# Layer-0 attention: keys kept one head per slot in a zero-padded tile, and the small steps of a round placed elsewhere

## The chip, the cores and the metric

The kernel runs on one core of one Trainium2 chip. Time is device time in microseconds for one launch of the whole program, which holds two transformer layers, each of an attention part and a mixture-of-experts part. The engines are named as in the profile: PE (TensorE matmul), PEld (its weight loads), DVE (VectorE), ACT (ScalarE), POOL (GpSimd), SP (the queue that issues DMAs).

## The reference, cut to what matters

Only the first part, the attention of layer 0, is touched. The input is 16 sequences of 512 tokens with 128 features. All of it is fp32.

```
xn = layernorm(x)
h = rmsnorm(xn, norm_w)
q = l2norm((h @ Wq) as 4 heads of 32)
k = l2norm((h @ Wk) as 2 heads of 32, each used by 2 query heads)
v = (h @ Wv) as 2 heads of 32, each used by 2 query heads
attn = softmax(where(causal, q @ k.T * exp(log_temperature), -inf))
x = x + xn + gate * (attn @ v) @ Wo + moe(xn)     # top 2 of 16 experts, chosen by xn @ Wr
```

The kernel computes the router's choice in the same loop as the attention and scatters each token's row to the two experts' regions of a DRAM buffer.

## The kernel before, in words

The loop runs over the 16 sequences, one per round b. In a round, five engines work from programs written out by hand, each in its own fixed order, and hand over through semaphores. There is no scheduler: an instruction that waits holds back all that stands behind it on its engine. The rounds overlap. Round b holds the scores, exponentials and values of sequence b, the transposes of q and k and the router's ranks of sequence b+1, and the projection of sequence b+2.

PE, in round b: `scores(b, u)` for u = 0 to 7 (lines 624 to 636). Unit u takes key tile kt = u // 2 and two of the four heads. Each head has its 32 features on its own 32 partitions of `kT` and `qT`, so the matmul of one head takes 32 of the array's 128 rows (32\*128 in the profile), and the two heads of a unit take different rows. Unit u has 512, 512, 384, 384, 256, 256, 128, 128 query columns. Behind the two heads' matmuls (L632) stand two bf16 matmuls that add the causal mask (L635). `values(b, kt)` (L647) multiplies the exponentials by v and by ones; `x_rows` transposes the normalised input of b+2 (L588, `a_xn`), `project(b+2, t)` (L602) makes q, k, v and router logits for 128 tokens, `q_columns` and `k_columns` transpose q and k of b+1 (L588, `a_qn`, `a_kn`), `ranks` (L610, L611) counts the tokens per expert, `output(b-1)` (L658) applies Wo. The scores have two PSUM buffers, so unit u waits for the exponentials of unit u-2. `x_rows`, `q_columns`, `k_columns` and `output` all write one PSUM tile, `ps_t`, so each waits until the former contents were read: `q_columns(b+1)` waits for `wo_used`, which `add_output` of DVE raises.

ACT: `exps` (L545) for each unit, and between them the copies out of PSUM: `xT_copy` (L511), `prj_copy` (L518), `qT_copy` (L529), `kT_copy` (L533), and `squares` (L523) and `odds` (L538).

DVE: `normalise(b-1)` (L403, L405: reciprocal and product), `statistics(b+3)` (L312, L315), `heads_rows(b+1)` (L344 to L352, waits for the factors of POOL), `add_output(b-1)` (L411), `choose` (L357 to L372), `keep_sum` (L331), `slots` (L378 to L397, waits for the ranks), `normal_rows(b+3)` (L323), `square_sums(b+2)` (L336).

POOL: `scatter(b, 0)`, `norms(b+3)`, `scatter(b, 1)`, `factors(b+2)`. A scatter is four indirect DMAs (L487), the last step of the factors is L479.

SP loads x for b+4 and stores the results of the round; its program is not changed.

Of the kernel before, what the change touches and what calls it, by code (L numbers as in the profile page):

```python
# [7 lines left out]
F32 = mybir.dt.float32  # L8
BF16 = mybir.dt.bfloat16
U32 = mybir.dt.uint32  # L10
ALU = mybir.AluOpType
# [83 lines left out]
def setup(nc, k, i):  # L95

    with ExitStack() as ctx:
# [9 lines left out]
        with nc.Block() as block:  # L108
# [48 lines left out]
            def _(dve):  # L157
                dve.wait_ge(loaded, 8 * 16)
# [38 lines left out]
def layer0_attention(nc, k, x_d, base_d, meta_d, xs_d):  # L197
# [4 lines left out]
    with ExitStack() as ctx:  # L202
# [20 lines left out]
        kT = sb("a_kT", [P, 2, L])  # L223
# [28 lines left out]
        ss_ready, fac_ready, qkv_ready, qn_ready = sem("a_ss_r"), sem("a_fac_r"), sem("a_qkv_r"), sem("a_qn_r")  # L252
# [19 lines left out]
        with nc.Block() as block:  # L272
# [29 lines left out]
            def _(dve):  # L302
# [35 lines left out]
                def heads_rows(b):  # L338
# [7 lines left out]
                                            fac[:, :, 0:H0].unsqueeze(3).to_broadcast([P, NT, H0, DH0]),  # L346
                                            ALU.mult).then_inc(qn_ready, 1)
# [78 lines left out]
                for b in range(NB):  # L426
# [80 lines left out]
            def _(act):  # L507
# [48 lines left out]
                for b in range(NB):  # L556
                    nxt, nxt2 = b + 1 < NB, b + 2 < NB
                    exps(b, 0)
                    exps(b, 1)
                    if nxt2:  # L560
                        xT_copy(b + 2)
                    exps(b, 2)
                    if nxt2:
                        prj_copy(b + 2, 0)
                    exps(b, 3)
                    if nxt2:
                        prj_copy(b + 2, 1)
                    exps(b, 4)
                    if nxt:
                        qT_copy(b + 1)  # L570
                    if nxt2:
                        prj_copy(b + 2, 2)
                    exps(b, 5)
                    if nxt:
                        kT_copy(b + 1)
                        odds(b + 1)
                    if nxt2:
                        prj_copy(b + 2, 3)
                    exps(b, 6)
                    exps(b, 7)  # L580
                    if nxt2:
                        squares(b + 2)

            @block.tensor
            def _(pe):
# [11 lines left out]
                def project(b, t):  # L597
                    pe.wait_ge(xT_sb, b + 1)
                    done(pe, prj_sb, NT * b + t)
                    if t in (0, NT - 1):  # L600
                        done(pe, rank_used, b - 1 if t == 0 or b < 2 else b)
                    nc.tensor.matmul(ps_p[:, 0:PRJ0], xnT[:, t * P:(t + 1) * P], k.w0[:], start=True, stop=True).then_inc(proj_ps, 1)  # L602

                def ranks(b):
# [3 lines left out]
                    pe.wait_ge(prj_sb, NT * 2 if b == 0 else min(NT * b + 2 * NT - 1, NT * NB))  # L608
# [4 lines left out]
                def q_columns(b):  # L613
                    pe.wait_ge(qn_ready, b + 1)
# [4 lines left out]
                def k_columns(b):  # L619
                    pe.wait_ge(qkv_ready, b + 1)  # L620
# [1374 lines left out]
```

## Time and profile before

| | us |
|---|---|
| median of 3 runs | 1692.21 (1688.83 to 1693.6) |
| the profiled execution: its own time | 1692.21 |
| its span, first to last instruction | 1690.5 |
| PE busy | 1500.7 (89%) |
| DVE busy | 1174.4 (69%) |
| ACT busy | 941.4 (56%) |
| POOL busy | 844.9 (50%) |

These shares are over the whole program. The attention of layer 0 takes the first 351 us of it, and its 16 rounds begin where the first 512-column scores of a round start on PE: 42.02, 64.48, 81.76, 99.98, 119.66, 139.14, 161.52, 178.80, 197.64, 220.05, 237.33, 256.07, 275.35, 297.93, 315.21 and 330.39 us. In the timeline, rows of the same instruction that follow one another are merged: "x4" is four of the profile's matmuls, and an fp32 matmul with another matrix counts as two of them, while a transpose counts as one. The time from one row's start to the next row's start is what the step takes on the engine; the ends of matmuls are modelled and overlap what follows.

### The profile page before, as it was taken

The page shows a single profiled execution, that of the slowest core. Times are in us where ns is not written, and L with a number is a line of the kernel's source. Part 1 is how long each engine was busy: PE and PEld are TensorE (multiplying, and loading weights), DVE is VectorE, ACT ScalarE, POOL GpSimd, SP SyncE. Part 2 cuts the span into 40 slices and gives each one's busy share as a digit, 9 for nine tenths or more (in the row PEclk, how much of TensorE's full clock was granted, in tenths as well). Part 3 has the DMA queues.
Part 4 walks back from the last instruction along what each step waited for, and adds up shares of the span by engine and source line. Part 5 has one row for each costly group of instructions (what it writes and reads, how often), then busy time and mean ns, then how long its engine had stood idle before and what let it go on. Part 6 is the DMA issues. An engine that isn't in the chain of part 4 may idle for free. (4 is left out here: it accounts for less than half of the span.)

```text
span 1690.5 us, 29816 instructions
## 1 busy us (share of the span) xinstructions
PE 1500.7 (89%) x9488; PEld 778.3 (46%) x9488; DVE 1174.4 (69%) x3105; ACT 941.4 (56%) x1805; POOL 844.9 (50%) x989
## 2 busy tenths in 40 slices
PE   3999998939996299999999999999999999639996
PEld 1444444429996133333333333333333333129996
DVE  3677777633333478989888898889988999224443
ACT  2555555514442137777777777777777777512221
POOL 4788888806001654556554655556555520104443
PEclk9999999959998559999999999999999999959998
DMA  1111111159998211122212221122211210067771
GB/s 34 50 53 51 58 57 46 52 160 277 300 299 241 68 52 47 55 75 72 62 46 62 76 61 55 56 71 75 64 52 55 67 57 5 26 214 233 237 239 64
DMA packets 141519, 165.75 MB, mean 98 GB/s; under 512 B 28010, under 2 KB 114154, under 8 KB 140138
## 3 DMA queue, kind: packets, MB, share of 16 engines
q1 hardware_dynamic: 86628, 70.75, 14.5%
q10 hardware_dynamic: 40912, 62.62, 12.0%
q0 software_dynamic: 13824, 30.47, 5.9%
q8 instruction: 78, 1.28, 0.3%
q14 instruction: 77, 0.63, 0.1%
HBM read 111.93 MB, written 51.30 MB: 97 GB/s over the span
## 5 line engine op out<-in xcount | busy, mean ns | idle before, releaser
L1529 DVE TENSOR_REDUCE c_mx<-c_ps_mx 128x1 f32<-128x512 f32 x1024 | 648.3, 682 | 86.9 <-PE c_ps_mx L1757 83.5
L1435 ACT ACTIVATE c_pt<-c_ps_e 128x512 f32<-128x512 f32 x1024 | 555.5, 602 | 198.0 <-PE c_ps_e L1729 193.5
L1757 PE MATMUL c_ps_mx<-c_kex,c_qst 72*128 72x512 bf16 x1024 | 399.4, 392 | 17.7 <-DVE c_mx L1529 9.4
L1729 PE MATMUL c_ps_e<-c_qst,c_kex 74*128 74x512 bf16 x1024 | 389.8, 383 | 1.7 <-ACT c_pt L1435 1.6
L1742 PE MATMUL c_ps_v<-c_pt,c_vp 128*32 128x512 f32 x2048 | 274.5, 608 | 1.1 <-ACT c_pt L1435 0.7
L1272 POOL DMA_INDIRECT c_gy<-ys,mt x128 | 124.3, 971 | 276.2 <-DMA mt<-meta 128.0
L1757 PEld LDWEIGHTS c_ps_mx<-c_kex,c_qst 72*128 72x128 bf16 x1024 | 100.9, 99 | 332.0 <-DVE c_mx L1529 230.0
L985 PE MATMUL f_ps_h<-f_xT,f_w 128*128 128x256 f32 x800 | 196.5, 385 | 0.0
L545 ACT ACTIVATE a_pt<-a_ps_s,temp 128x1024 f32<-128x1024 f32 (+3 forms) x128 | 113.1, 885 | 92.8 <-PE a_ps_s L635 90.4
L985 PEld LDWEIGHTS f_ps_h<-f_xT,f_w 128*128 128x128 f32 x800 | 145.4, 194 | 15.4
L487 POOL DMA_INDIRECT xs<-a_xn,a_meta x128 | 133.4, 1042 | 35.1 <-issue 32.6
L995 PEld LDWEIGHTS f_ps_y<-f_w,f_h 128*128 128x128 f32 x1120 | 144.5, 193 | 6.2
L995 PE MATMUL f_ps_y<-f_w,f_h 128*128 128x128 f32 x1120 | 144.7, 275 | 0.0
L938 POOL DMA_INDIRECT out<-f_y,f_x x80 | 76.8, 960 | 130.1 <-DVE f_y L1068 117.6
L1365 POOL DMA_INDIRECT rows<-c_row,c_bsl x64 | 64.0, 999 | 155.1 <-PE c_ps_v L1742 123.8
L1729 PEld LDWEIGHTS c_ps_e<-c_qst,c_kex 74*128 74x128 bf16 x1024 | 100.4, 98 | 72.7 <-ACT c_pt L1435 16.7
L1016 ACT ACTIVATE f_h<-f_ps_h,f_w 128x256 f32<-128x256 f32 x160 | 68.3, 474 | 88.8 <-PE f_ps_h L985 87.9
L1012 ACT ACTIVATE f_g<-f_ps_h 128x256 f32<-128x256 f32 x120 | 46.1, 384 | 120.9 <-PE f_ps_h L985 101.6
L632 PE MATMUL a_ps_s<-a_qT,a_kT 32*128 32x128 f32 (+3 forms) x512 | 108.4, 500 | 0.3
L973 PE MATMUL f_ps_x<-ident,f_x 128*128 128x128 f32 x240 | 47.3, 280 | 63.3 <-DMA f_x<-rows 39.7
L1072 DVE TENSOR_TENSOR f_y<-f_ps_y,f_w 128x256 f32<-128x256 f32 x80 | 33.9, 424 | 98.7 <-PE f_ps_y L995 98.7
L1060 DVE TENSOR_TENSOR f_h<-f_ps_h,f_g 128x256 f32<-128x256 f32 x120 | 50.9, 425 | 66.8 <-ACT f_g L1012 66.8
(225 smaller groups left out, 1898.8 us busy)
## 6 DMA issues: line engine op xcount, KB each, us to landing
f_w<-in_we ACTq DMA_DIRECT2D x80, 321.0 KB, 4.5
f_w<-in_we ACTq DMA_DIRECT2D x40, 576.0 KB, 4.4
c_qst<-qparts SPq DMA_DIRECT2D x45, 384.0 KB
f_x<-rows SPq DMA_DIRECT2D x40, 257.0 KB, 3.9
f_x<-xs SPq DMA_DIRECT2D x80, 128.0 KB, 4.6
ys<-f_y ACTq DMA_DIRECT2D x80, 128.0 KB, 4.3
qparts<-c_qp SPq DMA_DIRECT2D x16, 384.0 KB, 2.5
c_kex<-kparts SPq DMA_DIRECT2D x48, 96.0 KB
```

The source lines that it names most:

```text
L487: nc.gpsimd.indirect_dma_start(xs_d, bass.IndirectOffsetOnAxis(ap=meta[:, b % 2, c * NT + t:c * NT + t + 1], axis=0), xn[:, b % RX, t, :], ...
L545: nc.scalar.activation(pt[:, kt % 2, 2 * pr:2 * pr + 2, 0:n], ps_s[:, u % 2, :, 0:n], ACT.Exp, bias=k.temp[:, 3:4], scale=k.temp[:, 1:2]). ...
L632: nc.tensor.matmul(ps_s[:, u % 2, j, 0:L - kt * P], kT[r, b % 2, kt * P:(kt + 1) * P], qT[r, b % 2, kt * P:L], start=True, stop=False)
L938: nc.gpsimd.indirect_dma_start(ys_d, bass.IndirectOffsetOnAxis(ap=x[:, q, t, 2 * D:ROW].bitcast(U32), axis=0), y[:, q, t, :], None).then_i ...
L985: last = nc.tensor.matmul(ps_h[u][:, n, :], w[:, q, col:col + P], xT[:, q % 2, :], start=True, stop=True)
L995: last = nc.tensor.matmul(ps_y[q % 2][:, t * D:(t + 1) * D], h[:, q % 2, c, t * P:(t + 1) * P], w[:, q, col:col + D], start=c == 0, stop=c ...
L1272: nc.gpsimd.indirect_dma_start(gy[:, p, n, :], None, ys_d, bass.IndirectOffsetOnAxis(ap=mt[:, p, n:n + 1], axis=0)).then_inc(gathered[p], 16)
L1435: nc.scalar.activation(pt[:, s % 4, hl, :], ps_e[:, ring_bank(p, n)], ACT.Exp, scale=QSCALE).then_inc(exp_done, 1)
L1529: nc.vector.tensor_reduce(mx[:, g % 2, n % 16:n % 16 + 1], ps_mx[:, ring_bank(p, n)], AX, ALU.max).then_inc(mx_done, 1)
L1729: nc.tensor.matmul(ps_e[:, ring_bank(p, n)], kex[:, p, hl, kt * P:(kt + 1) * P], qst[:, p, HL * g + hl, :], start=True, stop=True).then_in ...
L1742: last = nc.tensor.matmul(ps_v[32 * hl:32 * (hl + 1), :], vp[:, p, kt, hl, :], pt[:, s % 4, hl, :], start=kt == 0, stop=kt == NT - 1)
L1757: nc.tensor.matmul(ps_mx[:, ring_bank(p, n)], qst[0:SROW, p, HL * g + hl, qt * P:(qt + 1) * P], kex[0:SROW, p, hl, :], start=True, stop=Tr ...
```

## The change

Four things are changed, all in the attention of layer 0.

The tile `kT` (128 partitions, one column per key) becomes `kz`, which has a slot of its own for each head: 128 partitions by 4 slots by 512 columns, twice for alternate rounds. Slot `head` holds that head's keys on its 32 partitions, and zeros on the other 96. DVE writes the zeros once in the setup. `kT_copy` fills the slots with four copies of 32 partitions where it had one of 128. A score matmul then contracts over all 128 partitions with the whole of `qT`. The mask's matmul now follows each head's matmul and no longer both.

On PE, `output(b-1)` comes behind `project(b+2, 1)`, `q_columns(b+1)` from before `project(b+2, 2)` to behind `project(b+2, 3)`, `k_columns(b+1)` from behind unit 5 to behind unit 6, and `ranks(b+1)` from there to between `values(b, 2)` and `values(b, 3)`. ACT and DVE follow suit: ACT has `xT_copy` before the exponentials of unit 1, `squares` before `qT_copy`, and `kT_copy` between the exponentials of units 6 and 7; DVE has `add_output` ahead of `heads_rows`, and `slots` ahead of `keep_sum`.

The semaphore `qn_ready` is gone: `q_columns` waits for `qkv_ready`, which is raised when q, k and v are all written.

The input tile `x0` and the new `kz` are freed when the attention of layer 0 ends.

```diff
@@ setup, vector @@
+                nc.vector.memset(k.kz[:], 0.0)
                 dve.wait_ge(loaded, 8 * 16)
@@ heads_rows @@
-                                            ALU.mult).then_inc(qn_ready, 1)
+                                            fac[:, :, 0:H0].unsqueeze(3).to_broadcast([P, NT, H0, DH0]), ALU.mult)
@@ vector, the round @@
-                    if b + 1 < NB:
-                        heads_rows(b + 1)
                     if b >= 1:
                         add_output(b - 1)
                     if b + 1 < NB:
+                        heads_rows(b + 1)
                         choose(b + 1)
+                        slots(b + 1)
                         keep_sum(b + 1)
-                        slots(b + 1)
@@ scalar @@
                 def kT_copy(b):
                     act.wait_ge(kT_ps, b + 1)
-                    nc.scalar.activation(kT[:, b % 2, :], ps_t[:], ACT.Copy).then_inc(kT_sb, 1)
+                    for head in range(H0):
+                        r = slice(head * DH0, (head + 1) * DH0)
+                        last = nc.scalar.activation(kz[r, b % 2, head, :], ps_t[r, :], ACT.Copy)
+                    last.then_inc(kT_sb, 1)
@@ tensor, waits @@
-                    if t in (0, NT - 1):
-                        done(pe, rank_used, b - 1 if t == 0 or b < 2 else b)
+                    if t == 0:
+                        done(pe, rank_used, b - 1)
...
-                    pe.wait_ge(prj_sb, NT * 2 if b == 0 else min(NT * b + 2 * NT - 1, NT * NB))
+                    pe.wait_ge(prj_sb, NT * min(b + 2, NB))
...
-                    pe.wait_ge(qn_ready, b + 1)
+                    pe.wait_ge(qkv_ready, b + 1)
@@ scores @@
                     for j in range(2):
-                        r = slice((2 * pr + j) * DH0, (2 * pr + j + 1) * DH0)
-                        nc.tensor.matmul(ps_s[:, u % 2, j, 0:L - kt * P], kT[r, b % 2, kt * P:(kt + 1) * P],
-                                         qT[r, b % 2, kt * P:L], start=True, stop=False)
-                    for j in range(2):
+                        nc.tensor.matmul(ps_s[:, u % 2, j, 0:L - kt * P], kz[:, b % 2, 2 * pr + j, kt * P:(kt + 1) * P],
+                                         qT[:, b % 2, kt * P:L], start=True, stop=False)
                         last = nc.tensor.matmul(ps_s[:, u % 2, j, 0:P], k.ident_b[:], k.causal[:], start=False, stop=True)
@@ tensor, the round (lines moved) @@
                     scores(b, 5)
-                    if nxt:
-                        k_columns(b + 1)
-                        ranks(b + 1)
                     values(b, 1)
                     if nxt2:
                         project(b + 2, 3)
+                    if nxt:
+                        q_columns(b + 1)
                     scores(b, 6)
+                    if nxt:
+                        k_columns(b + 1)
                     scores(b, 7)
                     values(b, 2)
+                    if nxt:
+                        ranks(b + 1)
                     values(b, 3)
@@ build @@
+        with ExitStack() as first:
+            k.x0 = first.enter_context(nc.sbuf_tensor("x0", [P, RX0, NT, D], F32))
+            k.kz = first.enter_context(nc.sbuf_tensor("kz", [P, 2, H0, L], F32))
```

On PE, the second half of a round in the middle of the loop, from the projections' third tile on. Before (`a_qn`, `a_kn`: transposes of q and k; `a_ps_s`: scores; `a_ps_v`, `a_ps_d`: values; `tri`, `ones_b`: ranks):

```order
L588 MATMUL a_ps_t<-ident,a_qn 128x128 x4
L602 MATMUL a_ps_p<-w,a_xnT 128x272
L632 MATMUL a_ps_s<-a_qT,a_kT 128x256 x2
L635 MATMUL a_ps_s<-causal,ident_b 128x128 x2
L588 MATMUL a_ps_t<-ident,a_kn 128x128 x4
L610 MATMUL a_ps_p<-a_ohb,tri 128x64
L611 MATMUL a_ps_p<-a_ohb,ones_b 128x64
L647 MATMUL a_ps_v<-a_pt,a_v 32x384 x4
```

And what the changed kernel has on PE from the last projection to the last values of the round:

```order
L603 MATMUL a_ps_p<-w,a_xnT 128x272
L589 MATMUL a_ps_t<-ident,a_qn 128x128 x4
L631 MATMUL a_ps_s<-a_qT,kz 128x128
L633 MATMUL a_ps_s<-causal,ident_b 128x128
L631 MATMUL a_ps_s<-a_qT,kz 128x128
L633 MATMUL a_ps_s<-causal,ident_b 128x128
L589 MATMUL a_ps_t<-ident,a_kn 128x128 x4
L631 MATMUL a_ps_s<-a_qT,kz 128x128
L633 MATMUL a_ps_s<-causal,ident_b 128x128
L631 MATMUL a_ps_s<-a_qT,kz 128x128
L633 MATMUL a_ps_s<-causal,ident_b 128x128
L645 MATMUL a_ps_v<-a_pt,a_v 32x256 x4
```

The transposes of q moved behind the last projection, those of k behind unit 6, and every pair of score matmuls and pair of mask matmuls became score, mask, score, mask.

On ACT, the same part of the round before, from the exponentials of unit 4 (`a_pt`), with the copies of q and k (`a_qT`, `a_kT`), the last two projections (`a_prj`) and the squares (`a_sq`):

```order
L545 ACTIVATE a_pt<-a_ps_s,temp 128x2x256
L529 ACTIVATE a_qT<-a_ps_t 128x512
L518 ACTIVATE a_prj<-a_ps_p 128x272
L545 ACTIVATE a_pt<-a_ps_s,temp 128x2x256
L533 ACTIVATE a_kT<-a_ps_t 128x512
L538 ACTIVATE a_el<-a_dl 128x4
L518 ACTIVATE a_prj<-a_ps_p 128x272
L545 ACTIVATE a_pt<-a_ps_s,temp 128x2x128 x2
L523 ACTIVATE a_sq<-a_prj 128x768
```

And after the change:

```order
L547 ACTIVATE a_pt<-a_ps_s,temp 128x2x256
L517 ACTIVATE a_prj<-a_ps_p 128x272
L547 ACTIVATE a_pt<-a_ps_s,temp 128x2x256
L517 ACTIVATE a_prj<-a_ps_p 128x272
L522 ACTIVATE a_sq<-a_prj 128x768
L528 ACTIVATE a_qT<-a_ps_t 128x512
L540 ACTIVATE a_el<-a_dl 128x4
L547 ACTIVATE a_pt<-a_ps_s,temp 128x2x128
L534 ACTIVATE kz<-a_ps_t 32x512 x4
L547 ACTIVATE a_pt<-a_ps_s,temp 128x2x128
```

The copy of k, once one instruction of 128 partitions between the exponentials of units 5 and 6, is now four of 32 partitions between those of units 6 and 7, and the squares stand ahead of the copy of q.

## Rows read from the trace of the kernel before

**Rows 1.** Busy time by stretch: length, engines' busy us (instructions), PEclk, DMA share, GB/s.
```profile
42.02:64.48 22.46, 22.46 (x137) 9.31 (x135) 12.12 (x68) 10.84 (x17) 16.62 (x19) 1.00 0.13 40
64.48:81.76 17.28, 17.00 (x147) 8.35 (x143) 14.81 (x55) 10.67 (x17) 13.88 (x17) 1.00 0.17 49
81.76:99.98 18.22, 17.22 (x146) 8.39 (x142) 13.83 (x52) 10.78 (x17) 15.53 (x19) 1.00 0.19 58
99.98:315.21 215.23, 198.88 (x1566) 95.54 (x1563) 159.08 (x585) 118.89 (x187) 181.78 (x206) 0.95 0.18 53
315.21:330.39 15.18, 14.94 (x135) 6.95 (x131) 12.43 (x42) 8.12 (x11) 11.89 (x11) 1.00 0.16 50
150.00:158.00 8.00, 6.80 (x35) 3.21 (x36) 6.28 (x38) 2.72 (x6) 6.39 (x11) 0.61 0.24 71
```

**Rows 2.** Timeline of PE, one round: start, us, engine, line, out<-in, count.
```profile
220.05 1.13 PE L632 MATMUL a_ps_s<-a_qT,a_kT 32*128 32x512 f32 x4
221.11 0.28 PE L635 MATMUL a_ps_s<-causal,ident_b 128*128 128x128 bf16 x2
221.33 1.13 PE L632 MATMUL a_ps_s<-a_qT,a_kT 32*128 32x512 f32 x4
...
229.44 0.70 PE L632 MATMUL a_ps_s<-a_qT,a_kT 32*128 32x256 f32 x4
230.07 0.28 PE L635 MATMUL a_ps_s<-causal,ident_b 128*128 128x128 bf16 x2
230.19 0.61 PE L588 MATMUL a_ps_t<-ident,a_qn 128*128 128x128 f32 x4
...
233.96 0.73 PE L602 MATMUL a_ps_p<-w,a_xnT 128*128 128x272 f32 x2
234.62 0.49 PE L632 MATMUL a_ps_s<-a_qT,a_kT 32*128 32x128 f32 x4
...
237.33 1.13 PE L632 MATMUL a_ps_s<-a_qT,a_kT 32*128 32x512 f32 x4
```

**Rows 3.** Timeline of PE in the first expert stage, full-width fp32 matmuls.
```profile
469.65 1.03 PE L985 MATMUL f_ps_h<-f_xT,f_w 128*128 128x256 f32 x4
470.52 1.05 PE L995 MATMUL f_ps_y<-f_w,f_h 128*128 128x128 f32 x8
```

**Rows 4.** Timeline of POOL, the same step of two successive rounds.
```profile
206.93 0.23 POOL L479 TENSOR_TENSOR a_fac<-a_ftmp,a_r 128x24 f32<-128x24 f32 x1
...
226.40 0.23 POOL L479 TENSOR_TENSOR a_fac<-a_ftmp,a_r 128x24 f32<-128x24 f32 x1
```

**Rows 5.** Waits from 50 to 400 us: who for whom, total us, times, longest.
```profile
PE a_ps_t L588 <- DVE a_bs L411: 13.7, 9, 2.0
```

**Rows 6.** Timeline of ACT, steps of one round.
```profile
219.19 0.83 ACT L523 ACTIVATE a_sq<-a_prj 128x768 f32<-128x768 f32 x1
...
231.07 0.59 ACT L529 ACTIVATE a_qT<-a_ps_t 128x512 f32<-128x512 f32 x1
231.55 0.40 ACT L518 ACTIVATE a_prj<-a_ps_p 128x272 f32<-128x272 f32 x1
...
235.37 0.56 ACT L545 ACTIVATE a_pt<-a_ps_s,temp 128x256 f32<-128x256 f32 x1 [0.24 <-PE a_ps_s L635]
```

**Rows 7.** Groups of ACT, shapes apart: count, busy us, mean ns, idle before.
```profile
L1469 ACT ACTIVATE c_k<-c_ps_j 32x512 f32<-32x512 f32 x16 | 9.1, 571 | 0.0
```

**Rows 8.** Timeline of DVE, from the ranks to the normalised output.
```profile
214.12 0.17 DVE L378 TENSOR_TENSOR a_pos<-a_ps_p,run 128x16 f32<-128x16 f32 x1 [1.52 <-PE a_ps_p L611]
...
220.05 0.95 DVE L336 TENSOR_REDUCE a_ss<-a_sq 128x24 f32<-128x768 f32 x1 [2.32 <-ACT a_sq L523]
...
224.30 0.69 DVE L405 TENSOR_TENSOR a_attnT<-a_ps_v,a_rs 128x512 f32<-128x512 f32 x1
```

**Rows 9.** Timeline of the setup: the first instruction of DVE.
```profile
9.50 0.35 DVE L160 TENSOR_SCALAR w<-su_w,su_g 128x256 f32<-128x256 f32 x1 [9.50 <-DMA br<-in_br]
```

**Rows 10.** Groups of POOL: a memset of 8224 fp32 columns.
```profile
L962 POOL MEMSET pads<- 128x8224 f32 x1 | 7.0, 6953 | 0.0
```

More of the change, by code:

```diff
@@ L222, in layer0_attention @@
         qT = sb("a_qT", [P, 2, L])
-        kT = sb("a_kT", [P, 2, L])
+        kz = k.kz
         pt = sb("a_pt", [P, 2, H0, L])
@@ L251, in layer0_attention @@
         xT_ps, xT_sb, proj_ps, prj_sb, sq_ready = sem("a_xT_ps"), sem("a_xT_sb"), sem("a_proj"), sem("a_prj_sb"), sem("a_sq_r")
-        ss_ready, fac_ready, qkv_ready, qn_ready = sem("a_ss_r"), sem("a_fac_r"), sem("a_qkv_r"), sem("a_qn_r")
+        ss_ready, fac_ready, qkv_ready = sem("a_ss_r"), sem("a_fac_r"), sem("a_qkv_r")
         qT_ps, qT_sb, kT_ps, kT_sb = sem("a_qT_ps"), sem("a_qT_sb"), sem("a_kT_ps"), sem("a_kT_sb")
@@ L558, in _ @@
                     exps(b, 0)
+                    if nxt2:
+                        xT_copy(b + 2)
                     exps(b, 1)
                     if nxt2:
-                        xT_copy(b + 2)
+                        prj_copy(b + 2, 0)
                     exps(b, 2)
                     if nxt2:
-                        prj_copy(b + 2, 0)
+                        prj_copy(b + 2, 1)
                     exps(b, 3)
-                    if nxt2:
-                        prj_copy(b + 2, 1)
                     exps(b, 4)
-                    if nxt:
-                        qT_copy(b + 1)
                     if nxt2:
@@ L573, in _ @@
                     exps(b, 5)
+                    if nxt2:
+                        prj_copy(b + 2, 3)
+                        squares(b + 2)
+                    if nxt:
+                        qT_copy(b + 1)
+                        odds(b + 1)
+                    exps(b, 6)
                     if nxt:
                         kT_copy(b + 1)
[L576 to L579, printed above, removed]
                     exps(b, 7)
-                    if nxt2:
-                        squares(b + 2)
             @block.tensor
@@ L619, in k_columns @@
                 def k_columns(b):
-                    pe.wait_ge(qkv_ready, b + 1)
                     pe.wait_ge(qT_sb, b + 1)
@@ L677, in _ @@
                     scores(b, 3)
+                    if nxt2:
+                        project(b + 2, 1)
                     if b >= 1:
                         output(b - 1)
-                    if nxt2:
-                        project(b + 2, 1)
                     values(b, 0)
                     scores(b, 4)
-                    if nxt:
-                        q_columns(b + 1)
                     if nxt2:
@@ L694, in _ @@
                         project(b + 2, 3)
+                    if nxt:
+                        q_columns(b + 1)
                     scores(b, 6)
+                    if nxt:
+                        k_columns(b + 1)
                     scores(b, 7)
                     values(b, 2)
+                    if nxt:
+                        ranks(b + 1)
                     values(b, 3)
@@ L717, in __init__ @@
         self.spares_out, self.pads_made = sem("spares_out"), sem("pads_made")
-        self.x0 = sb("x0", [P, RX0, NT, D])
         self.x0_in = [sem(f"x0_in{p}") for p in range(RX0)]
@@ L1930, in build @@
         k = Kept(nc, ctx)
-        setup(nc, k, i)
-        layer0_attention(nc, k, i["x"], base, meta, xs)
+        with ExitStack() as first:
+            k.x0 = first.enter_context(nc.sbuf_tensor("x0", [P, RX0, NT, D], F32))
+            k.kz = first.enter_context(nc.sbuf_tensor("kz", [P, 2, H0, L], F32))
+            setup(nc, k, i)
+            layer0_attention(nc, k, i["x"], base, meta, xs)
         group_table(nc, k, k.run0, E0, NG0, xs, "gt0")
```

2 lines of the change are left out of this document (removed).

## The prediction, made before the result was known

> **What bounds the kernel now.** I read the busy times by stretch first, then one round on PE, then POOL, then who waits for whom. All that changes lies in the 16 rounds of the first attention; the setup ahead of them gets a memset, and what follows only other addresses. In the stretches [rows 1] the reader is to see three regimes. The second round takes 17.28 us with PE busy for 17.00: PE bounds it. The 11 rounds from 99.98 to 315.21 take 215.23 us, 19.57 each, with PE busy for 18.1 each, part of that at a lower clock: something else sets their pace. It is POOL: the same step of two successive rounds [rows 4] lies 226.40 - 206.93 = 19.47 us apart. So PE has some slack of 19.47 - 17.0 = 2.5 us in these rounds, and it shows as a wait: the transposes of q sit 13.7 us in 9 rounds, up to 2.0 at a time, until DVE has read the output product [rows 5]. The clock of PE falls to half now and then: 150 to 158 us has a granted mean of 0.61 [rows 1], right behind one of these waits. Such a drop makes one long round, and the next one short, since POOL's pace absorbs it.
>
> **Score matmuls (the main term).** Before, a unit's two heads share the array: the 512-column pair takes 221.11 - 220.05 = 1.06 us, the 256-column pair 230.07 - 229.44 = 0.63 [rows 2]. The difference is 0.215 us for each 128 columns, with 0.20 on top of the 0.86. So the 384- and 128-column pairs, on the same line, take 0.85 and 0.42. The two pairs of each width make 2 x (1.06 + 0.85 + 0.63 + 0.42) = 5.92 us a round. After, each head takes the whole array, one behind the other. Full-width fp32 matmuls have a price in the trace: two of 256 columns take 470.52 - 469.65 = 0.87 us [rows 3], 0.2175 for each 128 columns of one head, with nothing on top. A round has 2 x 2 x (4 + 3 + 2 + 1) = 40 such pieces: 8.70 us. The masks before take 0.22 us when a narrow matmul follows (221.33 - 221.11) and 0.12 when a full one does (230.19 - 230.07) [rows 2]; a round has three of the first and five of the second, 1.26 us. Interleaved, a pair of masks may cost 0.12 to 0.22; I take 0.17, 1.36 for eight. PE's work grows by 2.78 + 0.10 = 2.9 us, from 17.0 to 19.9 a round. This alone passes POOL's 19.47.
>
> The row has the 0.20 us on each narrow pair, and 0.10 more behind a mask where the array's shape changes. [...]
>
> **Copies of k.** A copy of 32 partitions by 512 fp32 columns takes 0.571 us elsewhere in this kernel [rows 7], as much as one of 128 partitions (0.59, L529 in [rows 6]); started back to back they lie 231.55 - 231.07 = 0.48 us apart. Four take 1.92 + 0.1 us where one took 0.59. ACT has room for it in sum, but the copies now stand between the exponentials of units 6 and 7, and the last values wait for those. I follow the chain from a round's start at 0. The last projection starts at 233.96 - 220.05 = 13.9 us before; 0.28 of idle goes (17.28 - 17.00), the transposes of q and k and the ranks move behind it (1.0), and six units grow by 0.2175 x 36 - 5.08 = 2.75 and some 0.2 of masks: 15.5. Its end 0.7 later, then the copy 0.40, squares 0.83, copy of q 0.59 [rows 6], less 0.2 of overlap: 17.85. PE, done with unit 6 at about 17.2, waits 0.7 for it, since the transposes of k reuse the tile. Then transposes 0.6, four copies until the next may start 1.92, the exponentials 0.56 (L545 in [rows 6]), handovers of 0.15 in sum: 21.1. In between PE has unit 7, the third values and the ranks, about 2.2 us from 17.9 on, idle from 20.1: a wait of 1.0 to 1.1. The last values take 0.55: the next round starts at about 21.7 = 19.9 + 0.7 + 1.1.
>
> **What else moves, and costs nothing.** The wait of the transposes of q goes: `add_output` now stands ahead of `heads_rows`, and the transposes 5 us later. What is late next is the copy of q, as said. DVE's chain becomes longer, since the ranks come at the end of the round. Before, from the first read of the ranks to the normalised product it took 224.30 + 0.69 - 214.12 = 10.9 us, 2.3 of them waiting for the squares [rows 8]; now the squares are there, and `keep_sum`, some 0.7, is in it: 9.2. The ranks end about 1.5 us before the round's start, so the product is there at 7.7 and PE wants it for the output at about 8.5. The cover is 0.8 us; each us over it would be a wait every round. POOL gets the square sums at about 3.6, gives the factors about 5 later, and DVE wants them at 10.3. Its own 19.47 fit in 21.7. `q_columns` waits for all of q, k and v, ready by 12.3, wanted at 16.1. In the first rounds nothing is gained either. The memset has 4096 columns on an idle DVE that waits for loads until 9.50 us [rows 9]; POOL needed 6.95 us for 8224 columns [rows 10], so even at that rate it is done at some 5 us. Other addresses for the later stages: no row would let me price them, 0, within a us either way.
>
> **The sum**, against the profiled execution's own 1692.21 us, which is the median of the three:
> - round 0: +2.9 of work and +1.8 of waits: 4.7 (it starts at the lower clock, as before)
> - round 1: 21.7 - 17.28 = 4.4; round 2: 21.7 - 18.22 = 3.5
> - rounds 3 to 13: 11 x 21.7 - 215.2 = 23.5
> - round 14: +2.9 and the wait at the copies, 1.1: 4.0; round 15: +2.9
> Together 43 us: 1735. The clock is open. POOL no longer absorbs a drop, and one of some 7 us at half speed costs about 3. Three happened before, each behind a wait of nearly 2 us in one piece; now it is 0.7 and 1.1 with work between. I count one: 1738 us.
>
> **Bounds.** Copies hidden after all: 15 x 1.1 less. Masks at either end: 0.3 us a round, 4 to 5 us. Clock: 0 to 4 drops, -3 to +9. That makes 1718 to 1752.
>
> **Rivals.**
> - *Lighter*, 1698 to 1718: PE's work grows less than I think, because loads and masks hide in the wide matmuls, and the waits shrink, so rounds stay near POOL's 19.5 to 20.5. For it: PE would need only 0.4 us less to meet POOL's pace. Against it: the chain through the copies is on ACT and does not shrink with PE's work. At 20.3 a round it gives 1692 + 3 x 3 + 11 x 0.75 + 6, about 1715. Chance 0.08.
> - *Heavier*, above 1752: DVE's chain from the ranks outgrows its 0.8 us of cover, so that the output and with it all of PE wait each round, or clock drops come every other round. One us a round more gives 1738 + 15 = 1753. [...] Chance in all 0.09.
> - *Not slower*: the place is rounds 3 to 13, bound by POOL at 19.47. If zero rows cost nothing, so that full-width pairs ran in the 5.92 us of narrow ones, and the copies of 32 partitions took a quarter of the time, PE would need 17.0 a round, its waits for DVE would be gone, and POOL would go on at 19.47: 11 x (19.57 - 19.47) = 1 us less, and 0.3 less in rounds 1 and 2: 1690.5. It decides as soon as PE's round exceeds 19.5. For it: the long wait really goes. Against it: [rows 3] and [rows 7]. Chance 0.04.
>
> **How the numbers follow.** My own case has 0.79. Range 1718 to 1752, predicted 1738. A change of up to about 0.3% (5 us) can't be told from none in this kernel. Faster by more 0.02, within it 0.02, slower 0.96.
>
> **What would show it.** Right: rounds of about 21.7 us from the third to the fourteenth; score matmuls marked 128\*128 with 1.74 us for the two of a 512-column unit; POOL idle about 2 us a round; no wait of `a_qn`'s transposes on `a_bs`, but one of `a_kn`'s on the copy of q (0.7) and one of the values on the exponentials (1.1); the four copies at 0.57 each. Wrong: rounds of 19.5 with POOL never idle (lighter, or not slower), or PE waiting for `a_attnT` ahead of the output (heavier).

## The result, and the profile after

The changed kernel takes 1738.51 us in the median of 4 runs (1734.7 to 1743.93), the one before 1690.78 (1688.83 to 1693.6): 1.0284 times as long, 95% interval 1.0251 to 1.0316. In the profiled executions the spans are 1738.8 and 1690.5 us, 48.3 apart. The first attention ends with the last read of the output product at 397.9 us and no longer at 351.1: that is 46.8 of the 48.3, the rest of the program has the other 1.5.

The same stretches of the changed kernel as in [rows 1], each from one round's first score matmul to another's (round 0, 1, 2, 3 to 13, 14; the first round is round 0), by the same columns:

```profile
41.86:65.06 23.20, 21.11 (x137) 10.87 (x136) 10.02 (x58) 12.50 (x20) 16.59 (x19) 1.00 0.11 35
65.06:87.36 22.30, 20.21 (x146) 11.38 (x142) 14.42 (x55) 12.50 (x20) 16.06 (x19) 1.00 0.16 46
87.36:109.67 22.31, 20.22 (x147) 11.39 (x143) 14.42 (x55) 12.50 (x20) 16.22 (x20) 1.00 0.16 48
109.67:355.04 245.37, 222.35 (x1566) 125.24 (x1562) 157.33 (x587) 137.48 (x220) 175.31 (x203) 1.00 0.16 47
355.04:374.27 19.23, 17.86 (x134) 9.56 (x130) 12.12 (x43) 10.04 (x14) 13.08 (x12) 1.00 0.14 43
```

From round 1 on every full round takes the same 22.3 us with PE busy for 20.2, where there were 17.28 in round 1 and 19.57 in rounds 3 to 13. ACT is busy 12.5 us a round for 10.7, POOL 15.9 for 16.5.
```profile
43.81 1.93 PE L631 MATMUL a_ps_s<-a_qT,kz 128*128 128x512 f32 x2
45.57 0.22 PE L633 MATMUL a_ps_s<-causal,ident_b 128*128 128x128 bf16 x1
45.63 1.08 PE L631 MATMUL a_ps_s<-a_qT,kz 128*128 128x512 f32 x2
46.54 0.22 PE L633 MATMUL a_ps_s<-causal,ident_b 128*128 128x128 bf16 x1
```

The one takes 1.76 us up to its mask and the other 0.91, so the clock comes up from about half to full at about 45.5 us. After that it stays up through all rounds, until PE has done the last scores and values and waits for the last output (at about 394 us).

One round on PE, the rows that answer to [rows 2], and the two places where it waits:

```profile
243.51 1.12 PE L631 MATMUL a_ps_s<-a_qT,kz 128*128 128x512 f32 x2
244.47 0.22 PE L633 MATMUL a_ps_s<-causal,ident_b 128*128 128x128 bf16 x1
244.53 1.08 PE L631 MATMUL a_ps_s<-a_qT,kz 128*128 128x512 f32 x2
245.44 0.22 PE L633 MATMUL a_ps_s<-causal,ident_b 128*128 128x128 bf16 x1
245.50 1.08 PE L631 MATMUL a_ps_s<-a_qT,kz 128*128 128x512 f32 x2
...
258.94 0.72 PE L603 MATMUL a_ps_p<-w,a_xnT 128*128 128x272 f32 x2
...
261.52 0.66 PE L589 MATMUL a_ps_t<-ident,a_kn 128*128 128x128 f32 x4 [0.80 <-ACT a_qT L528]
...
265.24 0.43 PE L645 MATMUL a_ps_v<-a_pt,a_v 128*32 128x128 f32 x8 [1.29 <-ACT a_pt L547]
```

A unit of two 512-column heads with its masks takes 245.50 - 243.51 = 1.99 us, for 1.28 before. The long wait for `a_bs` of [rows 5] has gone; PE waits for the copy of q and for the last exponentials, in every round. ACT in the same round, the answer to [rows 6]:

```profile
259.70 0.40 ACT L517 ACTIVATE a_prj<-a_ps_p 128x272 f32<-128x272 f32 x1 [1.30 <-PE a_ps_p L603]
260.13 0.84 ACT L522 ACTIVATE a_sq<-a_prj 128x768 f32<-128x768 f32 x1
260.88 0.58 ACT L528 ACTIVATE a_qT<-a_ps_t 128x512 f32<-128x512 f32 x1
261.36 0.20 ACT L540 ACTIVATE a_el<-a_dl 128x4 f32<-128x4 f32 x1
261.45 0.56 ACT L547 ACTIVATE a_pt<-a_ps_s,temp 128x256 f32<-128x256 f32 x1
262.21 2.39 ACT L534 ACTIVATE kz<-a_ps_t 32x512 f32<-32x512 f32 x4 [0.20 <-PE a_ps_t L589]
264.62 0.56 ACT L547 ACTIVATE a_pt<-a_ps_s,temp 128x256 f32<-128x256 f32 x1
```

The reader sees the chain without a gap of more than 0.20 us: projection, its copy, squares, copy of q (PE waits for it to start the transposes of k), four copies of k, the last exponentials (PE waits again). And POOL, the answer to [rows 4]: its first step of the factors now stands idle until DVE has the square sums.

```profile
246.78 0.22 POOL L473 TENSOR_TENSOR a_ftmp<-a_ss,a_r2sq 128x24 f32<-128x24 f32 x1 [3.13 <-DVE a_ss L337]
```

### The profile page after: what moved, and what is told of

Same layout as the page of the kernel before. It is cut to its first block and busy times, and to the rows that moved or that the text cites. A ratio compares the mean times of both kernels' runs of the same rounds, so it can differ in the third digit from the quotient of the medians.

```text
span 1738.8 us, 29849 instructions
## 1 busy us (share of the span) xinstructions
PE 1536.5 (88%) x9488; PEld 820.9 (47%) x9488; DVE 1175.6 (68%) x3106; ACT 968.7 (56%) x1853; POOL 840.0 (48%) x989
## 3 DMA queue, kind: packets, MB, share of 16 engines
q8 instruction: 78, 1.28, 0.3%
## 5 line engine op out<-in xcount | busy, mean ns | idle before, releaser
L631 PE MATMUL a_ps_s<-a_qT,kz 128*128 128x128 f32 (+3 forms) x512 | 178.4, 462 | 0.0
L486 POOL DMA_INDIRECT xs<-a_xn,a_meta x128 | 129.3, 1010 | 37.2 <-issue 32.6
L631 PEld LDWEIGHTS a_ps_s<-a_qT,kz 128*128 128x128 f32 x512 | 78.6, 191 | 50.7 <-issue 40.0
```

What stands on the lines that cost most here:

```text
L486: nc.gpsimd.indirect_dma_start(xs_d, bass.IndirectOffsetOnAxis(ap=meta[:, b % 2, c * NT + t:c * NT + t + 1], axis=0), xn[:, b % RX, t, :], ...
L631: nc.tensor.matmul(ps_s[:, u % 2, j, 0:L - kt * P], kz[:, b % 2, 2 * pr + j, kt * P:(kt + 1) * P], qT[:, b % 2, kt * P:L], start=True, sto ...
```

## The experiments

In the tables and below, "a round" is the time between two rounds' first score matmuls in the middle of the loop. Ratios are to the kernel before, timed beside each experiment on the same chip. "Full clock" is a granted clock of 1.00 in the profile, "half clock" one of 0.50; where a time is given at which the clock first comes up, it is read as above.

### Which part of the change costs what, and the clock

**e1_order_only**: the changed kernel without the padding: no `kz`, no memset, and both masks behind both heads again.

```diff
-            for head in range(H0):
-                r = slice(head * DH0, (head + 1) * DH0)
-                last = nc.scalar.activation(kz[r, b % 2, head, :], ps_t[r, :], ACT.Copy)
-            last.then_inc(kT_sb, 1)
+            nc.scalar.activation(kT[:, b % 2, :], ps_t[:], ACT.Copy).then_inc(kT_sb, 1)
...
-                nc.tensor.matmul(ps_s[...], kz[:, b % 2, 2 * pr + j, ...], qT[:, b % 2, kt * P:L], ...)
+                nc.tensor.matmul(ps_s[...], kT[r, b % 2, ...], qT[r, b % 2, kt * P:L], ...)
```

> The changed kernel with the padding undone: scores on 32 rows of the array from kT, pairs side by side, one copy of k, no memset. The new order of all engines stays. My theory (POOL sets the pace once PE has slack; the order alone is worth nothing): rounds of about 19.5 us with POOL never idle, 1691 us, within 5 of the kernel before. Rival (the new order has a chain of its own that costs): rounds above 20 and PE still waiting for the exponentials, 1700 us or more. Clock: if full-width score matmuls are what kept it up, drops come back and the first round starts slow again (clock up near 55 us and not near 45).

Measured: 1750.13 us, 1.0371 (1.035 to 1.0393). This is slower than the whole change. My theory missed by 59 us. The rival gave only a lower bound, 1700, and named the wrong wait; what was expected of the clock, if full-width matmuls had kept it up, came true. Ten rounds (1 to 10) take 23.9 us each, and the three after them 20.7 to 20.8. The stretches of a slow round, then of the first and the second part of another one, and of one late round, by the columns of [rows 1]:

```profile
208.31:232.20 23.89, 22.00 (x146) 10.75 (x143) 14.26 (x55) 10.72 (x17) 16.11 (x19) 0.79 0.15 45
234.50:244.70 10.20, 9.08 (x36) 5.23 (x38) 7.42 (x17) 4.53 (x7) 6.98 (x6) 0.54 0.12 35
244.80:258.30 13.50, 12.73 (x112) 5.48 (x104) 6.65 (x39) 6.10 (x11) 9.13 (x13) 0.97 0.17 55
303.99:324.69 20.70, 17.84 (x146) 8.42 (x142) 14.30 (x55) 10.62 (x17) 13.71 (x17) 1.00 0.15 46
```

The clock falls to half for 10.2 us of each such round, from some 3 us behind its start on (the 0.54 is a stretch that begins a little early), and recovers. A late round, with the clock up, shows the order's own price: its timeline on PE has these waits, 2.9 us in all. The row ahead of them is from a slow round: the same wait, and the transposes right behind it are the first matmuls at half clock, 1.11 us for 0.66.

```profile
235.94 1.11 PE L585 MATMUL a_ps_t<-ident,a_xn 128*128 128x128 f32 x4 [1.12 <-DVE a_xn L323]
...
307.73 0.66 PE L585 MATMUL a_ps_t<-ident,a_xn 128*128 128x128 f32 x4 [1.12 <-DVE a_xn L323]
310.17 0.91 PE L628 MATMUL a_ps_s<-a_qT,a_kT 32*128 32x384 f32 x4 [0.20 <-ACT a_pt L543]
312.57 1.16 PE L654 MATMUL a_ps_t<-wo,a_attnT 128*128 128x128 f32 x8 [0.76 <-DVE a_attnT L404]
321.73 0.66 PE L585 MATMUL a_ps_t<-ident,a_kn 128*128 128x128 f32 x4 [0.77 <-ACT a_qT L527]
```

With the ranks at the end of PE's round, DVE makes the slots, the normalised rows and the output product after them, and PE with its short scores arrives before these are there. So the order costs 20.7 - 19.5 = 1.2 us a round with the clock up, and 3.2 more in a round with a drop. Why the drops stop at round 11, with the same waits in the rounds, isn't shown (two shorter ones come in the last two rounds). The first score matmul starts at 42.06 us at half clock (2.08 us for the pair, where it is 1.13 at full clock), and the clock comes up at 54.5.

**e2_padding_only**: the kernel before with `kz`, its four copies, the memset, and each mask behind its head; no engine's order is changed otherwise. The edit is the reverse of the one above, on the kernel before.

> The kernel before with the padding alone: kz, four copies of 32 partitions, the memset, score and mask interleaved, but every engine in its old order, where the copies of k stand between the exponentials of units 5 and 6 and the last projection is still ahead of them. My theory: PE's work is 20.2 us a round and nothing long waits behind the copies, so rounds of about 20.5: 11 x 0.9 + 3.2 + 2.3 + 2 x 2.9 = 21 us more than before, about 1712. Rival (the padding is the whole loss and the new order costs nothing): 22.3 us a round as in the changed kernel, 1738. Clock as in the changed kernel: up at about 45 us, no drop.

Measured: 1701.66 us, 1.0067 (1.0043 to 1.009); a round is 19.76 us. One stretch over 13 rounds:

```profile
62.30:319.12 256.82, 256.82 (x1850) 148.09 (x1846) 185.81 (x691) 160.75 (x261) 214.61 (x241) 1.00 0.18 53
```

PE is busy for every microsecond of it, at full clock: the kernel has gone from POOL's pace to PE's, and they lie only 0.3 us apart. The expectation was 10 us too high, since it took 20.2 us for PE's work from the changed kernel's busy time, plus 0.3 of wait. The forecast's own count, 19.9, was nearer. Round 0 takes 20.38 us for 22.46 before; the clock comes up at 45.0 us and not at 56.1.

**e9_wide_one_copy**: order-only, with one edit. The scores read all 128 rows of one `kT`, so they are sums over heads.

```diff
-                nc.tensor.matmul(ps_s[...], kT[r, b % 2, ...], qT[r, b % 2, kt * P:L], ...)
+                nc.tensor.matmul(ps_s[...], kT[:, b % 2, ...], qT[:, b % 2, kt * P:L], ...)
```

> The order-only kernel with one edit: its score matmuls read all 128 rows of kT and qT, so that the two heads of a unit no longer share the array, with one copy of k, pairs still side by side. The scores are sums over all heads, so the values are not the reference's. Order-only ran at 23.9 us a round with the clock at half for 10.2 us of each. Theory A (matmuls on the full array hold the clock where narrow ones with the same waits let it fall): no drop, PE's 20.2 and the 0.8 of the transposes of k make 21.0 us a round, 1715: wider matmuls are faster here. Theory B (the four copies, the memset or the interleaving held the clock): drops remain and the rounds grow to 25 or more, 1760.

Measured: 1717.99 us, 1.0164 (1.0134 to 1.0193), 32 us less than order-only for more matmul work. A round is 21.09 us, and the clock does not fall. One stretch:

```profile
150.00:300.00 150.00, 142.55 (x1005) 82.10 (x1004) 102.35 (x386) 76.14 (x120) 112.78 (x134) 1.00 0.17 52
```

The clock comes up at 46.6 us and stays. This fits theory A and speaks against B, since the copies, the memset and the interleaving are not in it. But the wide matmuls also fill time: PE waits 1.1 us a round here and 2.9 in order-only. Width and waits are parted only by the next one.

**e12_narrow_twice**: the changed kernel, with its waits, and narrow scores that are done twice over for units 0 to 5, with both masks behind both heads.

```diff
-                    for j in range(2):
-                        nc.tensor.matmul(ps_s[...], kz[:, b % 2, 2 * pr + j, ...], qT[:, b % 2, ...], start=True, stop=False)
+                    for j, end in [(0, True), (1, True), (0, False), (1, False)] if kt <= 2 else [(0, False), (1, False)]:
+                        r = slice((2 * pr + j) * DH0, (2 * pr + j + 1) * DH0)
+                        nc.tensor.matmul(ps_s[...], kz[r, b % 2, 2 * pr + j, ...], qT[r, b % 2, ...], start=True, stop=end)
```

> The changed kernel with its score matmuls on 32 rows again, but done twice over for units 0 to 5, the second time over the first, so that PE is not given more idle time; kz, the four copies, the order and the two waits of 0.8 and 1.3 us a round stay. The doubled narrow pairs take 2 x 2 x (1.06 + 0.85 + 0.63) + 0.84 = 11.0 us a round where the wide ones took 8.7, so PE's busy share is higher than in the changed kernel. Theory A (the width of the matmuls holds the clock, at the same or more busy time): the clock comes up near 55 us and falls again in many rounds, which are longer than 25 us then, 1790 us or more. Theory B (it is only how much PE idles, and wide matmuls fill the time): up near 45 us, no drop, rounds of about 24.7, 1775.

Measured: 1814.51 us, 1.0755 (1.0698 to 1.0812). PE has the same two waits as in the changed kernel (0.80 and 1.29), and more work in the rest of the round. The waits, then a round without and one with a drop by the columns of [rows 1]:

```profile
248.93 0.66 PE L589 MATMUL a_ps_t<-ident,a_kn 128*128 128x128 f32 x4 [0.78 <-ACT a_qT L528]
252.66 0.43 PE L647 MATMUL a_ps_v<-a_pt,a_v 128*32 128x128 f32 x8 [1.27 <-ACT a_pt L547]
...
144.10:167.38 23.28, 21.24 (x170) 10.78 (x166) 14.27 (x55) 12.50 (x20) 16.09 (x19) 1.00 0.16 47
167.38:198.67 31.29, 29.25 (x171) 14.10 (x167) 14.29 (x55) 12.49 (x20) 16.41 (x19) 0.73 0.11 35
```

Rounds 1 to 4 take 23.28 us each at full clock. From round 4 on (144.10 us) the rounds alternate between 23.28 and 31.29 us, and each long one has the clock at half for 17.1 us; in round 0 it comes up at 62.8 us. Theory A: at these waits the narrow matmuls lose the clock and the wide ones, which keep PE busy for less time, don't. They don't lose it in every round, though: what decides in which round it falls stays open. That the wide ones never do is no accident of one round length: in all seven kernels here with full-width scores (the changed one, e2, e4, e5, e6, e8 and e9, with rounds of 19.8 to 22.3 us) no drop comes before PE has done the last round's scores and values. The time lies 25 us above what I had put as a lower bound for it.

**e10_order_squares_late**: order-only, with `squares` behind `exps(b, 7)`.

```diff
                        prj_copy(b + 2, 3)
-                       squares(b + 2)
...
                    exps(b, 7)
+                   if nxt2:
+                       squares(b + 2)
```

> The order-only kernel with the squares behind the last exponentials, so that the transposes of k wait 0.8 us less. Theory A (it is PE's idle time, several waits of about a microsecond within a few us, that drops the clock of narrow matmuls, and less of it holds the clock): few or no drops, rounds of 20 to 20.8, about 1700. Theory B (the other wait, for the normalised rows of x at the start of the round, is enough): drops every round, 23 to 24 us, 1740 or more.

Measured: 1734.61 us, 1.0275 (1.0247 to 1.0302). The rounds go 23.5, 21.9, 20.0, 23.4 and over again: three of four have a drop, and one has none. The waits that are left in a round are 1.1 us for the normalised rows and in part of them 0.8 for the output product. So theory B holds in the main, though it said drops in every round and 1740 us or more; less waiting makes the drops rarer and does not end them.

The four combinations in one table, with the round at full clock (for before from e3 below, where no drop occurs; 1689 is the middle one of the five medians that the kernel before has beside the result and the experiments):

| | old order | new order |
|---|---|---|
| narrow scores | 1689 us; 19.45 a round | 1750; 20.7 a round, 23.9 with the drops |
| padded scores | 1702; 19.76 | 1739; 22.30 |

### What the two waits are worth

**e4_squares_late**: the same edit as in e10, on the changed kernel.

> The changed kernel with the squares moved back behind the last exponentials, so that the copy of q comes 0.84 us earlier. My theory: the wait of the transposes of k (0.80) goes, the one of the last values (1.29) stays, since its chain from these transposes is unchanged: rounds of 21.5, 14 x 0.8 = 11 us faster than the changed kernel, 1727. Rival (DVE and POOL want the squares early, or the wait only moves): no gain, 1738.

Measured: 1728.17 us, 1.0229 (1.021 to 1.0247), a round of 21.58, so 0.72 less. From 50 to 380 us PE has only this wait of any length left:

```profile
PE a_ps_v L646 <- ACT a_pt L547: 19.4, 15, 1.3
```

The wait for the copy of q was worth what the chain said, and the other is unchanged at 19.4 us in 15 rounds.

**e5_copies_on_dve**: the changed kernel with the copies of k on DVE.

```diff
                        choose(b + 1)
+                       k_slots(b + 1)      # waits for kT_ps; four tensor_copy of 32 partitions
                        slots(b + 1)
```

> The changed kernel with the four copies of k on DVE, between the choice of experts and the slots, where DVE sat idle 6.25 us a round, and no longer ahead of the last exponentials on ACT. My theory: the wait of the last values (1.29) goes; the copies end some 3 us after the transposes of k, just after the new round could begin, so a wait of 0.3 us comes ahead of the first scores: rounds of 21.3, 15 x 1.0 = 15 us faster than the changed kernel, 1724. Rival (the last values wait for something else, for example PE's own work, or DVE's chain to the output now comes late by more than its cover): no gain or a loss, 1735 to 1745.

Measured: 1736.04 us, 1.0274 (1.0247 to 1.03), a round of 22.29: the theory missed by a us a round. The wait of the last values is gone, and PE's waits are these, from 50 to 390 us:

```profile
PE a_ps_t L594 <- ACT a_qT L537: 11.2, 14, 0.8
PE a_ps_s L636 <- issue: 8.6, 15, 0.6
PE a_ps_t L661 <- DVE a_attnT L412: 3.2, 14, 0.9
```

Its DVE shows why:

```profile
220.15 2.79 DVE L404 COPY kz<-a_ps_t 32x512 f32<-32x512 f32 x4 [4.59 <-PE a_ps_t L594]
222.97 0.17 DVE L378 TENSOR_TENSOR a_pos<-a_ps_p,run 128x16 f32<-128x16 f32 x1
```

The copies end at 222.94, and the round's first scores start at 223.04: they now wait for the copies themselves. The slots start 1.1 us after the ranks were there, which takes DVE's chain past its cover, and the output waits. So the expected 0.3 in front of the scores is 0.6, with the output's wait and some smaller gaps beside it. A wait of 1.3 us went and as much came back in pieces.

**e6_full_copies**: the changed kernel with four copies of 128 partitions; each slot then holds all heads, and the scores are sums.

```diff
-                last = nc.scalar.activation(kz[r, b % 2, head, :], ps_t[r, :], ACT.Copy)
+                last = nc.scalar.activation(kz[:, b % 2, head, :], ps_t[:], ACT.Copy)
```

> The changed kernel with each of the four copies of k over all 128 partitions, so that every slot of kz holds all heads and the scores are sums over heads. Theory A (successive ACT instructions on different partitions don't overlap): four copies take 4 x 0.48 = 1.95 us until the next may start, as I had counted, and not 2.42; the wait of the last values is 0.8, rounds 21.8, 15 x 0.47 = 7 us faster than the changed kernel, 1731. Theory B (it is something else about these copies, for example the last one's semaphore or reading one PSUM tile four times): 22.3 and 1738 as before.

Measured: 1732.02 us, 1.0266 (1.0238 to 1.0295), a round of 21.84. On ACT:

```profile
258.13 2.07 ACT L533 ACTIVATE kz<-a_ps_t 128x512 f32<-128x512 f32 x4 [0.20 <-PE a_ps_t L588]
260.05 0.59 ACT L546 ACTIVATE a_pt<-a_ps_s,temp 128x256 f32<-128x256 f32 x1
```

From the first copy to the next instruction it is 1.92 us here, four times 0.48, and 264.62 - 262.21 = 2.41 in the changed kernel. One copy takes about the same in both, 0.60 and 0.59. It is the overlap of 0.1 us between neighbours that is lost in the changed kernel: theory A, and the round is shorter by 0.46 as expected. This edit changes two things, the number of partitions of a copy and whether neighbours are on the same ones. The trace of the kernel before parts them. In layer 1 two copies of 32 partitions, both of the same ones, stand behind one another:

```profile
570.10 0.59 ACT L1468 ACTIVATE c_kp<-c_ps_j 32x512 bf16<-32x512 f32 x1 [2.29 <-PE c_ps_j L1768]
570.60 0.57 ACT L1469 ACTIVATE c_k<-c_ps_j 32x512 f32<-32x512 f32 x1
```

They lie 0.50 us apart at 0.59 each, so they overlap. What costs the overlap is the change to another group of partitions, and not that a copy is narrow.

### Who sets the pace

**e3_add_first**: the kernel before, with `add_output(b - 1)` ahead of `heads_rows(b + 1)` on DVE.

> The kernel before with one edit: add_output ahead of heads_rows on DVE, so that the transposes of q no longer wait for the output product to be read. My theory (POOL-bound at 19.47): the 13.7 us of that wait reappear elsewhere, 1691 us within 3. Rival (PE-bound, the wait is real loss): 11 to 14 us faster, about 1678.

Measured: 1687.88 us, 1.0001 (0.9987 to 1.0014); the kernel before took 1687.28 beside it. A round is 19.45, and the factors of POOL come at that pace:

```profile
225.64 0.23 POOL L478 TENSOR_TENSOR a_fac<-a_ftmp,a_r 128x24 f32<-128x24 f32 x1
245.08 0.23 POOL L478 TENSOR_TENSOR a_fac<-a_ftmp,a_r 128x24 f32<-128x24 f32 x1
```

The long wait is now two, 0.63 us for `a_qn` and 0.81 for `a_ohb`. The drops of the clock vanish as well, and neither that nor the wait changes the time: in the kernel before both were covered by POOL.

**e7_pool_less**: the kernel before, with three steps of the factors on DVE.

```diff
-                    fc.link(nc.gpsimd.tensor_tensor(ftmp[:, 0], ss[:], bc, ALU.mult))
-                    fc.link(nc.gpsimd.tensor_scalar(ftmp[:, 1], ftmp[:, 0], 1e-24, None, ALU.max))
...
-                    nc.gpsimd.tensor_tensor(fac[:], ftmp[:, 2], r2[...], ALU.mult).then_inc(fac_ready, 1)
+    # the first two behind the square sums, the last ahead of the products of heads_rows, on nc.vector
```

> The kernel before with three of the four steps of the head factors (a product, a maximum, the last product) moved from POOL to DVE; POOL keeps the power. POOL has about 1.05 us less in a round. My theory (POOL sets the pace of rounds 3 to 13): 18.4 us a round, 11 x 1.05 = 11 us faster than before, 1679. Rival (PE or the chain through the factors sets it): no change or slower, 1690 to 1695, since DVE has 0.9 us more.

Measured: 1674.38 us, 0.9915 (0.9896 to 0.9934), a round of 18.33; the time is 14 us less than before, where I had 11. POOL sets the pace of the kernel before, shown by taking work from it.

**e8_after_pool_less**: the same on the changed kernel.

> The changed kernel with the same three steps moved from POOL to DVE. My theory (the changed kernel is bound by PE and ACT, POOL idles 3 us a round): no gain, 22.3 a round, 1738 within 3. Rival (POOL still has a part in the pace): up to 11 us faster, 1727.

Measured: 1739.49 us, 1.0299 (1.0273 to 1.0325), a round of 22.30: nothing, as it should be where POOL idles 3.1 us a round.

**e11_pool_less_more**: the kernel before with the edits of e3 and e7, and two steps of the norms (the variance plus epsilon, the square of r) on DVE as well.

> The kernel before with add_output ahead of heads_rows, the three steps of the factors on DVE as in pool_less, and two more steps of the norms (variance plus epsilon, the square of r) on DVE. POOL has 0.6 us less a round than in pool_less. My theory (POOL still sets the pace there, 18.33): 17.75 a round, 11 x 0.6 = 6.5 us faster than pool_less, about 1668, ratio 0.988 to the kernel before. Rival (PE's 17.3, the handovers or DVE's longer chain take over): 1672 to 1680.

Measured: 1659.62 us, 0.9822 (0.9801 to 0.9843). A round is 17.35 us, less than expected: I had counted the two steps at 0.6, and it was 1.0. In e7 the first of them took 0.59 us by itself, and each had a gap behind it. This is next to the 17.28 that PE alone needed in [rows 1], so the next step would have to be taken from PE. It is 30 us faster than the kernel before.

## Why the prediction was right, and where it missed

It said 1738 us, and 1738.51 was measured. The direction and the mechanism held in the main: PE's longer work passes POOL's pace, and the copies of q and k, which PE waits for, add the rest. That the number came out to half a microsecond is luck. The rounds with the copies of k came 7.8 us longer than counted and the later stages 1.5; against that, round 0 came 4.0 us shorter and the drop of the clock that was counted at 3 did not come.

- **What bounds the kernel before.** POOL, at 19.47, with slack on PE: e7 shows it, and e3 shows that the long wait for `a_bs` was worth nothing.
- **The score matmuls.** PE's work from 17.0 to 19.9: e2 has 19.76 a round without any wait. The pair of 512 columns with its masks was to take 1.91, and takes 1.99 first and 1.94 after. Two small errors nearly cancel in it: a head of 512 columns takes 0.91 us up to its mask for the 0.87 from [rows 3], and a mask 0.06 for 0.085. Two narrow heads of 512 columns side by side took 1.06 us, and two wide ones take 1.82 behind one another, 1.7 times as long.
- **What the padding costs as a whole.** I called the matmuls the main term. The term is right as work, and misleading as a cause: by itself all of it but 0.3 us a round goes into slack that POOL left. Padding alone costs 0.7% (e2). The waits of the new order, which stood in the sum as 1.8 us a round, are the larger part.
- **The copy of q.** It was to be ready at 17.85, and is at 261.46 - 243.51 = 17.95. PE waits 0.80 for 0.7; e4 takes it away.
- **The copies of k.** This step failed in its size: I took four copies back to back at 0.48 each, from two neighbouring rows that both use all partitions. They lie 0.60 apart (2.41 us for the four), 0.49 a round more, since each is on another group of partitions (e6). The rest of this chain was sized well: from the start of the transposes of k to the last values it is 265.24 - 261.52 = 3.72 us, and without the copies 1.31 for the 1.31 counted. The wait was 1.29 us for 1.0 to 1.1, and the round 22.30 for 21.7. Over rounds 1 to 13 that is 8 us.
- **The clock.** This step failed. I counted one drop in the changed kernel, +3, and there is none. I had round 0 at 27.2 us, and it is 23.20: the clock comes up at 45.5 us and not at 56, with the first full-width matmuls. The reason I gave for fewer drops, shorter waits with work between, is not it: e12 has these same waits, and more work in the round, and from round 5 on falls every other round. The width of the score matmuls holds the clock: e9 has no drop in its rounds, where e1 has half clock for 10.2 us of each of ten, and e12 has it for 17.1 us of every second round from round 5 on, where the changed kernel has none.
- **DVE's chain.** The output product was to be there at 7.7 us of a round, and wanted at 8.5. It is there at 227.69 + 0.69 - 221.20 = 7.2 and wanted at 8.4: covered. In e1 and e5, where PE is shorter or DVE later, this cover is the thing that gives out.
- **The memset and the rest.** The memset takes 3.47 us from 1.72 on, well before the loads at 9.47. The later stages have 1.5 us more, which no experiment followed up; runs of one and the same kernel differ by more.

By stretch the sum was: rounds 0, 1 and 2 +4.7, +4.4 and +3.5, measured +0.7, +5.0 and +4.1; rounds 3 to 13 +23.5, measured +30.1; rounds 14 and 15 +4.0 and +2.9, measured +4.05 and +2.9; the clock +3, measured 0.

At full clock one can also build the changed round up: 19.45 before, 20.7 with the new order (e1), 21.09 with wide matmuls (e9), 22.30 with the four copies, interleaved masks and memset. The same padding costs 0.3 in the old order, where the copies of k have nobody waiting for them at once. What the change costs is that order, and the copies in the place where the order puts them. PE's round in the changed kernel is 20.21 busy for 19.76 in e2; about 0.3 of this 0.45 is that the first 0.15 us of each of the two waits hides under the modelled end of the matmul ahead (the next matmul would have started at 260.56, the wait is counted from 260.72). With that, PE's own work is 19.9 us, as forecast.

## What to carry to other kernels

Find who sets the pace before pricing an edit: here a term of 2.8 us a round on the busiest engine cost 0.3, and a wait of up to 2.0 us cost nothing, since a half-busy engine (POOL, 50% over the program) set the pace in that stage. A chain that hops between two engines at the end of a round (projection, copy, squares, copy, transposes, copies, exponentials) made PE wait 2.1 us a round here, since PE had too little other work queued beside it; put the copies where their reader is far away, as the old order had them. And when you take one part of a change away, look at the granted clock before believing the difference: the order alone cost 3.7%, 63 us, and ten rounds with a drop of the clock at 3.2 us each are half of that.

## What the runs showed of the hardware

**The clock depends on how the array is used, not only on waits.** With the same order, the same two waits in every round and more work on PE, matmuls on 32 rows, two side by side, lose the clock to half (granted 0.50) for 17.1 us of every second round from round 5 on, and matmuls on 128 rows keep it at full (1.00), once it is up, until the scores and values of the last round are done (e12 and the changed kernel). Every kernel with full-width scores here came up to full clock at 45 to 48 us; those with narrow ones at 52 to 63. The waits of PE tell only a part: before has three drops, each behind one of 1.75 to 1.95 us (for `a_bs`), and e3, where the longest before the last output is 0.81 us, has none up to there; but e11, with no wait above 0.3 us from 66 us on, has one at 291.6 us all the same. PE's busy column doesn't tell narrow from wide either: 21.24 of 23.28 us in the round of e12 right before the first drop, and 20.21 of 22.30 in the changed kernel, which has none. Narrow matmuls don't always lose the clock: e3 keeps it, and so do rounds 1 to 4 of e12 and 11 to 13 of e1.

**Neighbouring ACT instructions overlap by 0.1 us on the same partitions, and not across groups of 32.** Four copies of 512 columns: 1.92 us for 128 partitions each, 2.41 us for 32 partitions each in turn (e6 and the changed kernel); two copies of 32 partitions on the same group lie 0.50 apart (before, layer 1). DVE's four copies of the same kind take 0.70 each without overlap (e5).

**Padding to the full array is nearly free for short matmuls.** From one unit of two 128-column heads, with its masks, to the next, in the kernel before (the first of the two starts at 234.62 in [rows 2]) and in e2:

```profile
235.26 0.49 PE L632 MATMUL a_ps_s<-a_qT,a_kT 32*128 32x128 f32 x4
...
237.25 0.38 PE L635 MATMUL a_ps_s<-a_qT,kz 128*128 128x128 f32 x2
237.86 0.44 PE L635 MATMUL a_ps_s<-a_qT,kz 128*128 128x128 f32 x2
```

This is 0.64 us narrow and 0.61 wide, where two heads of 512 columns go from 1.28 to 1.99. What a narrow pair saves in columns at this width (0.22 us for 128 of them, from [rows 3]) is no more than the 0.20 us that each pair has on top, by the prediction's estimate from [rows 2], and the dearer masks.
